# Rows of unit length for a block attention, made inside the turns of the attention ahead of it

### Which function is being tuned?

```python
x = x + tanh(g_xattn[0]) * xattn(x, ctx)              # stage 0
xhat = layernorm(x).reshape(4, 2048, 256)
# stage 1, on xhat:
xn   = xhat / max(norm(xhat), 1e-12) * sqrt(256) * gamma   # "unit rows", gamma folded into the weights
light = local_attention(xn @ wq, xn @ wkv) @ wo       # windows of 128 tokens, 8 heads
s     = einsum('bnd,d->bn', xhat, routing_token)      # the "dots"
scores = exp(coor_descent(s, k))                      # 50 steps
# the best 256 rows of each 512 get a second, heavy attention
```

### What does the change do?

The statistics, the scales, the unit rows and the dots of batches 0 to 6 move into the turns of stage 0 (batch b is measured in turn b+3 and made in turn b+4; the rows of batch 6 behind the last turn). Batch 7 is made at the start of stage 1, as before on VectorE. The folding of gamma goes to GpSimd in the turns 0 and 1. The dots are now a GpSimd product in place, followed by a ScalarE copy with a running sum. The load of the first rows into xn is issued in stage 0; the transposes of the dots come behind the first projections on TensorE. Cut to its core:

```diff
+EARLY_UNITS = B - 1
+def units_sync(sp, e, s):
+    u = s.units
+    for b in range(EARLY_UNITS):
+        if b == 3:
+            sp.wait_ge(s.xnT_psum, KD * B)
+            sp.wait_ge(u.stored[0], 16)
+            sp.dma_start(e.xn[:], u.rows[0]).then_inc(s.next.parts[0].sems["loaded"], 16)
+        sp.wait_ge(u.sems["ready"], TB * (b + 1))
+        sp.dma_start(u.rows[b], u.unit[:, b % 2, :, :]).then_inc(u.stored[b % 2], 16)
+def sum_of_products(act, e, u, b):
+    for t in range(TB):
+        act.wait_ge(u.sems["product"], b + 1)
+        tile = u.unit[:, b % 2, t, :]
+        e.nc.scalar.activation(tile, tile, ACT.Copy, accum_out=u.raw[:, b * TB + t:b * TB + t + 1]).then_inc(u.sems["dot"], 1)
+def product(pool, e, u, b):
+    pool.wait_ge(u.stored[b % 2], 16 * (b // 2 + 1))
+    tiles = u.unit[:, b % 2, :, :]
+    e.nc.gpsimd.tensor_tensor(tiles, tiles, u.token.rearrange("p (o d) -> p o d", o=1).broadcast_to([P, TB, D]), ALU.mult)\
+        .then_inc(u.sems["product"], 1)
+def dots(pool, e, u, b):
+    c = slice(b * TB, (b + 1) * TB)
+    pool.wait_ge(u.sems["dot"], TB * (b + 1))
+    e.nc.gpsimd.tensor_tensor(u.dots[:, c], u.raw[:, c], u.norm[:, c], ALU.mult).then_inc(u.sems["dots"], 1)
 def xattn_act(act, order, e, s):
+    def unit_rows(b):
+        act.wait_ge(u.sems["scaled"], b + 1)
+        wait_for(act, u.sems["dots"], b - 1)
+        for t in range(TB):
+            n = b * TB + t
+            nc.scalar.activation(u.unit[:, b % 2, t, :], e.x_all[:, n, :], ACT.Identity, bias=u.shift[:, n:n + 1],
+                                 scale=u.scale[:, n:n + 1]).then_inc(u.sems["ready"], 1)
             for f in range(KD):
                 query(n + 1, f)
+        if u and 0 <= n - 4:
+            unit_rows(n - 4)
...
             copy_max(n)
+        if u and 0 <= n - 4:
+            sum_of_products(act, e, u, n - 4)
...
+    if u:
+        unit_rows(EARLY_UNITS - 1)
 def xattn_dve(dve, order, e, s):
+    def unit_stats(b):
+        dve.wait_ge(e.x_updated, s.x_before + TB * (b + 1))
+        for t in range(TB):
+            order.mark(dve.bn_stats(u.stats[:, t, :], e.x_all[:, b * TB + t, :]))
+        order.settle()
+        wait_for(dve, u.sems["scaled"], b - 1)
+        for t in range(TB):
+            dve.bn_aggr(u.mean_var[:, b % 2, t, :], u.stats[:, t, :]).then_inc(u.sems["measured"], 1)
+        dve.wait_ge(u.sems["measured"], TB * (b + 1))
         if n + 2 < B:
             stats(n + 2)
+        if u and 0 <= n - 3 < EARLY_UNITS:
+            unit_stats(n - 3)
         if now:
             maxima(n, 1)
 def xattn_pool(pool, order, e, s):
+    # unit_scales(b): ten small operations on 128x4, two of them powers
+    # fold_gamma(w): six tensor_scalar on 128x512, in the turns 0 and 1
+        for n in range(B + 2):
+            if n + 2 < B:
+                xn_scales(n + 2)
+            if n < 2:
+                fold_gamma(n)
+            if n + 1 < B:
+                add_bias(n + 1)
+            if 0 <= n - 3 < EARLY_UNITS:
+                unit_scales(n - 3)
+            if 0 <= n - 4:
+                product(pool, e, u, n - 4)
+            if 0 <= n - 4:
+                dots(pool, e, u, n - 4)
 def colt_sync(sp, e, s):
-    with sp.Fori(0, B // 2) as j:
-        for h, unit in enumerate(unit_buffers(e)):
-            ...
-    sp.wait_ge(s.sems["dots_ready"], 1)
-    load_rows(light, 0)
     for r in range(NR // (TB * P)):
         sp.dma_start(s.T["routed_out"][r * TB * P:(r + 1) * TB * P, :].rearrange("(t p) d -> p t d", p=P),
                      e.x_all[:, NT:NT + TB, :]).then_inc(s.sems["zero_rows"], 16)
     sp.dma_start(s.T["routed_out"][NR:NR + P, :], e.x_all[:, NT, :]).then_inc(s.sems["zero_rows"], 16)
+    sp.wait_ge(s.sems["unit_ready"], TB)
+    sp.dma_start(units[B - 1], s.units.unit[:, (B - 1) % 2, :, :]).then_inc(s.units.stored[(B - 1) % 2], 16)
+    for h in range(2):
+        sp.wait_ge(s.units.stored[h], 16 * B // 2)
 def colt_pe(pe, e, s):
-    pe.wait_ge(s.sems["dots_ready"], 1)
-    for t in range(TB):
-        last = nc.tensor.transpose(...)
     turn_x(light, 0)
     keys(light, 0)
     values_of_tokens(light, 0)
     queries(light, 0)
+    pe.wait_ge(s.units.sems["dots"], EARLY_UNITS)
+    pe.wait_ge(s.sems["dots_ready"], 1)
+    for t in range(TB):
+        last = nc.tensor.transpose(...)
     pe.wait_ge(s.sems["shifted"], 1)
 def colt_act(act, order, e, s):
     copy_xT(light, 0)
+    copy_values(light, 0)
+    copy_queries(light, 0)
+    sum_of_products(act, e, s.units, EARLY_UNITS - 1)
     shifted_exp(1)
     nc.scalar.activation(s.limit[0:B, 0:1], s.shift[0:B, :], ACT.Exp).then_inc(s.sems["cd_exp"], 1)
-    copy_values(light, 0)
-    copy_queries(light, 0)
 def colt_dve(dve, order, e, s):
-    # gamma into 12 weight blocks; statistics, scales, unit rows and dots of all 8 batches
+    # statistics, scales, unit rows and dots of batch 7 alone, with copy_keys(light, 0) between
+    for h in range(2):
+        dve.wait_ge(u.stored[h], 16 * B // 2)
     dve.wait_ge(s.sems["cd_psum"], 1)
 def colt_pool(pool, order, e, s):
     # the two powers, now for batch 7 alone
+    product(pool, e, u, EARLY_UNITS - 1)
+    dots(pool, e, u, EARLY_UNITS - 1)
```

More of the change, by code:

```diff
@@ L235, in flamingo_kernel @@
             s.previous = plans[-1] if plans else None
+            if plans:
+                plans[-1].next = s
             half = STAGES.index(name) % 2
@@ L469, in plan_xattn @@
     s.turns = B + 4 if s.front else B + 2
+    s.units = plan_units(s, T, sem, small) if L == "L0" else None
+    if s.units:
+        s.sync_program = units_sync
     s.pe, s.act, s.dve, s.pool = xattn_pe, xattn_act, xattn_dve, xattn_pool
@@ L717, in xattn_pe, with plan_units @@
             ranks(n - 3)
+EARLY_UNITS = B - 1
+def plan_units(s, T, sem, small):
+    u = Names()
+    u.token = s.w.take(D)
+    s.loads.append((u.token, T["L0_ffn_q_routing_token"].broadcast_to([P, D])))
+    u.rows = T["unit_rows"].rearrange("(b t p) d -> b p t d", p=P, t=TB)
+    c = Carver(small, 0, MOE_N)
+    u.minus_mean, u.rstd, u.n2 = (c.take(NT) for _ in range(3))
+    u.rnorm, u.scale, u.norm, u.shift, u.raw, u.dots = (c.take(NT) for _ in range(6))
+    u.first = c.at
+    u.unit = c.take(2, TB, D)
+    u.end = c.at + S
+    c = Carver(small, u.end, MOE_N)
+    u.stats, u.mean_var = c.take(TB, 6), c.take(2, TB, 2)
+    u.rest = c.at
+    u.sems = {n: sem(f"{s.name}_unit_{n}") for n in ("measured", "scaled", "ready", "product", "dot", "dots")}
+    u.stored = [sem(f"{s.name}_unit_stored{h}") for h in range(2)]
+    return u
+def units_sync(sp, e, s):
[21 more added lines that the diff above has]
+    e.nc.gpsimd.tensor_tensor(u.dots[:, c], u.raw[:, c], u.norm[:, c], ALU.mult).then_inc(u.sems["dots"], 1)
 def xattn_act(act, order, e, s):
@@ L1106, in scatter, with unit_scales, fold_gamma @@
                                          m.y_rows[b % Y_BUFS][:, t, :], None).then_inc(m.scattered_s[b % Y_BUFS], 16)
+    u = s.units
+    def unit_scales(b):
+        c = slice(b * TB, (b + 1) * TB)
+        pool.wait_ge(u.sems["measured"], TB * (b + 1))
+        mean, var = u.mean_var[:, b % 2, :, 0], u.mean_var[:, b % 2, :, 1]
+        order.mark(nc.gpsimd.tensor_scalar(u.minus_mean[:, c], mean, -1.0, None, ALU.mult))
+        step(nc.gpsimd.tensor_scalar(u.n2[:, c], var, LN_EPS, None, ALU.add))
+        step(nc.gpsimd.tensor_tensor(u.rstd[:, c], u.n2[:, c], e.minus_half[:], ALU.pow))
+        step(nc.gpsimd.tensor_tensor(u.n2[:, c], u.rstd[:, c], u.rstd[:, c], ALU.mult))
+        step(nc.gpsimd.tensor_tensor(u.n2[:, c], u.n2[:, c], var, ALU.mult))
+        step(nc.gpsimd.tensor_scalar(u.n2[:, c], u.n2[:, c], float(D), 1e-24, ALU.mult, ALU.max))
+        step(nc.gpsimd.tensor_tensor(u.rnorm[:, c], u.n2[:, c], e.minus_half[:], ALU.pow))
+        step(nc.gpsimd.tensor_tensor(u.scale[:, c], u.rstd[:, c], u.rnorm[:, c], ALU.mult))
+        step(nc.gpsimd.tensor_tensor(u.norm[:, c], u.n2[:, c], u.rnorm[:, c], ALU.mult))
+        nc.gpsimd.tensor_tensor(u.shift[:, c], u.minus_mean[:, c], u.scale[:, c], ALU.mult).then_inc(u.sems["scaled"], 1)
+    def fold_gamma(w):
+        c = s.next
+        pool.wait_ge(c.weights_loaded, 16 * len(c.loads))
+        for k in range(KD):
+            g = c.gamma[w][:, k:k + 1]
+            for matrix, times in ((c.wk, D ** 0.5), (c.wv, D ** 0.5), (c.wq, D ** 0.5 * CD ** -0.5)):
+                nc.gpsimd.tensor_scalar(matrix[w][:, k, :], matrix[w][:, k, :], g, times, ALU.mult, ALU.mult)\
+                    .then_inc(c.sems["setup"], 1)
+    if u:
+        add_bias(0)
+        for n in range(B + 2):
[11 more added lines that the diff above has]
+                dots(pool, e, u, n - 4)
+        return
     if not m:
@@ L1969, in plan_colt @@
         s.loads.append((g, T[f"L0_ffn_gamma_{part}"]))
-    s.token = take(D)
-    s.loads.append((s.token, T["L0_ffn_q_routing_token"].broadcast_to([P, D])))
     take = s.a.take
@@ L1989, in plan_colt @@
```

(70 more changed lines are left out.)

### What did one profiled run look like?

How to read it: one execution, slowest core, us unless ns; L and a number is a source line. 1 busy time by engine, 2 the same in 40 slices (tenths; PEclk the granted TensorE clock), 3 DMA queues, 4 the chain that set the end, 5 groups by cost and what they waited for, 6 DMA issues and landing times. The chain is left out here.

```text
span 2801.7 us, 39386 instructions
## 1 busy us (share of the span) xinstructions
PE 2442.2 (87%) x13940; PEld 1603.7 (57%) x13940; DVE 1408.2 (50%) x3210; ACT 894.7 (32%) x2007; POOL 524.1 (19%) x443
## 2 busy tenths in 40 slices
PE   4894399999999987897899898996897699999998
PEld 2442267666666664443566574443554477777776
DVE  4897565575455554786332363335797322222222
ACT  1231155544444443232222221223554222222222
POOL 1110122244000101210323000000264311111111
PEclk9897699999999999898899958998998799999999
DMA  5000300112000100100000108702022522221211
GB/s 179 1 1 25 107 16 9 47 65 80 23 24 23 46 23 23 63 1 16 0 0 0 32 0 276 262 0 98 1 69 73 217 34 34 33 35 31 35 31 27
DMA packets 73745, 144.40 MB, mean 52 GB/s; under 512 B 11592, under 2 KB 62536, under 8 KB 71120
## 3 DMA queue, kind: packets, MB, share of 16 engines
q1 hardware_dynamic: 41808, 101.47, 10.6%
q0 software_dynamic: 16368, 26.23, 4.8%
q10 hardware_dynamic: 15408, 14.50, 1.8%
HBM read 107.42 MB, written 71.09 MB: 64 GB/s over the span
## 5 line engine op out<-in xcount | busy, mean ns | idle before, releaser
L1751 PE MATMUL PS<-mem,ctx2T 128*128 x1136 | 350.9, 462 | 2.0 <-ACT ctx2T L1814 1.1
L1751 PEld LDWEIGHTS PS<-mem,ctx2T 128*128 128x128 f32 x1136 | 211.8, 191 | 109.2 <-issue 5.1
L308 POOL TENSOR_TENSOR rstd<-var_eps,minus_half 128x4 f32<-128x4 f32 x50 | 50.9, 1019 | 859.1 <-DVE var_eps L265 506.6
L1933 POOL DMA_INDIRECT out_x<-xnT,moe_small x71 | 110.2, 1553 | 487.2 <-ACT xnT L1828 487.2
L1897 DVE TENSOR_TENSOR ctx2T<-PS,ctx2T 128x352 f32<-128x352 f32 x142 | 74.5, 525 | 246.7 <-PE PS L1751 246.7
L1773 PE MATMUL PS<-mem,moe_small 128*128 x852 | 195.7, 379 | 1.1 <-DVE moe_small L1905 1.1
L916 DVE RECIPROCAL mem<-PS 128x512 f32<-128x512 f32 x48 | 160.8, 3349 | 14.2 <-PE PS L600 14.2
L1773 PEld LDWEIGHTS PS<-mem,moe_small 128*128 128x128 f32 x852 | 156.4, 190 | 19.9 <-issue 1.4
L2567 DVE TENSOR_REDUCE moe_small<-PS 128x2 f32<-128x1024 f32 x64 | 78.5, 1226 | 140.5 <-PE PS L2215 140.5
L911 DVE TENSOR_REDUCE mem<-PS 128x32 f32<-128x2048 f32 x48 | 109.9, 2290 | 65.2 <-PE PS L560 65.2
L2376 ACT ACTIVATE mem<-PS,moe_small 128x512 f32<-128x512 f32 x128 | 86.8, 683 | 158.1 <-DVE moe_small L2567 158.1
(11 more groups left out here) (349 smaller groups left out, 4554.9 us busy)
## 6 DMA issues: line engine op xcount, KB each, us to landing
slots<-in_trash_rows SPq DMA_DIRECT2D x8, 4290.0 KB, 62.7
mem<-in_L_ffn_experts SPq DMA_DIRECT2D x8, 2176.0 KB, 14.3
xn<-unit_rows SPq DMA_DIRECT2D x15, 512.0 KB, 4.0
xn<-slots ACTq DMA_DIRECT2D x53, 130.0 KB, 2.1
x_all<-in_x SPq DMA_DIRECT2D x8, 512.0 KB, 9.8
mem<-unit_rows SPq DMA_DIRECT2D x8, 512.0 KB, 4.2
out_x<-x_all ACTq DMA_DIRECT2D x8, 512.0 KB, 3.0
mem<-slots ACTq DMA_DIRECT2D x18, 130.0 KB, 2.1
```

The source lines that it names most:

```text
L1751: last = nc.tensor.matmul(PS[:, 1 + 2 * g + half, 0:HE], m.rowT[:, j % 2, k, :], w[:, :, at:at + HE], start=k == 0, stop=k == KD - 1)
L1933: nc.gpsimd.indirect_dma_start(s.T["out"], bass.IndirectOffsetOnAxis(s.token[:, j % 4:j % 4 + 1], 0), m.result[:, j % 4, :], None, compute ...
```

### What were the times without the change?

| | |
|---|---|
| time, median of 3 runs | 2806.86 us (2806.68 to 2810.84) |
| the profiled execution | 2803.77 us, span 2801.7 us |
| busy: PE, DVE, ACT, POOL | 2442.2, 1408.2, 894.7, 524.1 us |
| mean granted TensorE clock | 0.936 of full speed |
| L308 POOL TENSOR_TENSOR (a power on 128x4), x50 | 1019 ns each |
| L2367 ACT ACTIVATE with a running sum, 128x128 | 378 ns each |

### Did it help?

Faster: a run takes 1.7% less time than it did.

The changed kernel takes 2759.69 us (median of 4 runs, 2757.67 to 2763.55) against 2806.77 us: ratio 0.9831, 95% interval 0.9814 to 0.9848. That is 47.1 us less; 2760 us were predicted.

The account below looks back on a forecast made before the run. The prediction took VectorE's preparation alone to bound the kernel at the seam between stage 0 and the light attention. It summed 2806.9 - 53 (seam) + 6 (stage 0) = 2760 us, range 2749 to 2772.

Parts of the forecast that it names:

- 53 us won at the seam: From the last update of x to the first light scores: falls from 81 to about 28 us.
- 6 lost in stage 0: Stage 0: added statistics, contention, the routing token's load and ScalarE's insertions cost 6 us together.
- What bounded it: At the seam of 81 us, nothing but VectorE's preparation bounds the kernel; TensorE idles 66.2 us until all dots are there.
- a chain over SyncE: Seam after the change: rows of batch 6, weights, zero rows, store of batch 7, then shift; about 28 us.
- The last term: End of the seam: 3 us more until the shift is set.
- the first was right in size: Seam's start: batch 6's scales, one product, ScalarE's sum and rows take about 6 us before SyncE leaves stage 0.
- The projections: First block, in the seam: projections take less than the chain over SyncE to the shift.
- Statistics in the turns: Ahead of the second maxima: about 2.2 us of work, 0.97 us idle; 1.2 us more in three or four turns.
- GpSimd and ScalarE have room in a turn of 22 us: Turns of stage 0: both engines have room for the work moved there; no separate cost given.
- The prediction's two terms: Seam and stage 0: a gain of 53 us and a loss of 6 us.
- The way it might have ended slower: Stage 0: product, sum and dots delay next exponentials, 8 us or more in seven turns; about 2815 us; slower 0.03.

Follow-up runs that it names:

- the repeat: The changed kernel run once more, unaltered, for a second trace: 2763.18 us, ratio 0.9833 to the kernel before.
- the variants: Five edits of the changed kernel: store first 2755.5 us, statistics twice 2763.75, product twice 2762.55, gamma on VectorE 2756.68, dots ahead of projections 2763.88.

### Why was the prediction right, and what it missed?

The change made the kernel 47.1 us faster, 2759.69 us after 2806.77 (ratio 0.9831, 0.9814 to 0.9848); 2760 us had been predicted, as 53 us won at the seam between stage 0 and the light attention, less 6 lost in stage 0.

- **What bounded it.** That TensorE idled for the preparation alone was right. That this was VectorE's alone was not quite: in two places VectorE itself idled, 11.2 us in all, for GpSimd's powers on all 32 tiles, as two rows of the kernel before show. From the last update of x to the first light scores it was 81.0 us before and 24.7 after. These 56.3 us, in which seven of eight batches' statistics, rows and dots no longer stand, are the main cause of the outcome.

```profile
286.69 0.19 DVE L2480 TENSOR_TENSOR moe_small<-moe_small 128x32 f32<-128x32 f32 x1 [5.62 <-POOL moe_small L2685]
...
292.87 0.19 DVE L2484 TENSOR_TENSOR moe_small<-moe_small 128x32 f32<-128x32 f32 x1 [5.54 <-POOL moe_small L2687]
```

- **What ends the seam now.** Predicted as a chain over SyncE: leave stage 0 about 6 us behind the update, 6 us of weights, 5.5 of zero rows, 4 to 8 for the store of batch 7, 3 to the shift, given as 28 in all, though its own 24 and 3 make 27. Measured: 6.2, 6.8, 5.1, 5.2 and 1.5, together 24.7. With the store ahead of the zero rows the seam fell to 19.2 us; with 5.7 us of gamma work put back on VectorE it stayed at 24.6. So the chain is shown. The last term was 1.5 us too long, and the first was right in size but not in content: GpSimd's scales of batch 6, counted in it, were done as the update ended; product, sums and rows filled it.
- **The projections.** Predicted to take less than this chain, and they did. With the dots turned ahead of the first projections again, as in the kernel before, the seam was 32.1 us, so 7 of the 56 come from the order. Before, TensorE also waited 3.6 us behind the dots for the load of the first rows, which is now issued in stage 0; no run separates that part.
- **Statistics in the turns.** Predicted 1.2 us in each of three or four turns; it was 0.8 in each of three (10.13 us between two maxima instead of 9.35). VectorE's idle 0.97 us was used up first, as said, and the added work took 1.85 us, not 2.2. Doubling these statistics cost 1.44 us in each of the same turns.
- **The step that failed** is "GpSimd and ScalarE have room in a turn of 22 us". ScalarE has. GpSimd's work fits its idle time too, but it keeps VectorE out: in turn 6 a rotation sum of 1.23 us took 2.96 since GpSimd's product had started 0.12 us ahead of it, and 2.94 in the second trace of the changed kernel. With the product doubled, VectorE's normalised rows took 3.05 us instead of 1.37 in turn 4. The prediction had put contention into its 6 us as a lump without a mechanism, and named no price for folding gamma on GpSimd. From the first maxima on, stage 0 grew by 6.7 us: 2.4 for the statistics, 1.7 for this collision, 1.5 in turns 0 to 2 (0.75 of it a second collision, behind the gamma work), 0.8 behind the last maxima, 0.3 in small differences. With the folding back on VectorE the turns 0 to 2 took 58.8 us instead of 64.1 (62.6 before), so the folding may cost more than the 1.5 says; that is a single trace.
- **The sum.** 56.3 less 6.7, and 2.6 lost ahead of the first maxima at TensorE's lower clock, give the 47 us between the two traces at the first light scores. Whether the 2.6 are the change's is open: seven traces with the same code up to there scatter by 3.8 us, but all lie above the one trace of the kernel before, the shortest by 0.1 us. The prediction's two terms missed by 3.3 and by 0.7 us (3.3 with the 2.6), and with the 2.6 the misses cancelled. Behind the first light scores the changed kernel lost another 7.0 us in the traces, for which the prediction had no term: 3.0 since TensorE, which had idled 7.45 us, ran at half clock until 296 us (the repeat lost 2.9 there), 1.1 in a second stretch at half clock in the light attention, 2.9 behind 1059 us. The traced spans so differ by 40.0 us and the medians by 47.1, 44.5 in the repeat. A hit within 0.3 us is luck where one kernel's runs lie 6 us apart.
- **The way it might have ended slower**, the chain of product, sum and dots reaching into the next turn's exponentials, did not occur: it was priced at 8 us in each of seven turns, and stage 0 grew by 6.7 us in all.

Open: the length of the stretches at half clock in stage 0; one place in the light attention where these kernels differ by up to 3 us, with 7 us at half clock in the changed kernel, 3 in the kernel before and none in four of the variants; and the 2.9 us behind 1059 us. No run isolates any of them.

### What carries over to other kernels?

Work taken out of a seam is worth the whole seam only until the next chain ends it: follow every engine's queue from the last release, the DMA-issuing engine's too, and add up starts of rows. A store that somebody waits for goes ahead of transfers that nobody needs yet; here that was 5.5 us of the seam for moving two lines. When work moves to GpSimd, count its big elementwise operations as time that VectorE may lose, and look at which VectorE operations they will meet; a tenth of a microsecond decides which of the two waits, so such a cost comes and goes with changes elsewhere.

### What did the runs show of the hardware?

- A GpSimd operation on 128x1024 that starts first delays VectorE operations on SBUF tensors by nearly its remaining time: a sum with two inputs took 2.96 us instead of 1.23 (1.88 us of the product were left), and four operations on 128x256 took 3.05 and 3.40 instead of 1.37. VectorE's maxima and reciprocals, which read PSUM, kept their times beside it (2.27 to 2.29 and 3.34 to 3.36 us).
- It works the other way too. Where VectorE's sum started 0.05 us ahead of GpSimd's product it kept its 1.23 us, and the product took 3.02 instead of 2.00. A GpSimd power on 128x4 took 2.08 us instead of 1.04 beside VectorE's rotation, this row of the changed kernel's turn 4:

```profile
163.64 2.08 POOL L1205 TENSOR_TENSOR moe_small<-moe_small,minus_half 128x4 f32<-128x4 f32 x1
```

- A delay of VectorE can be followed by a lower clock of TensorE. With the product doubled, TensorE waited 2.33 us, and its next stretch ran at 0.50 of full speed (1.2 of 2.4 GHz) for over 4 us, and to the loss of 1.7 us in that turn came 1.8 in the next.
